# Attention with column sums of head pairs on four partition groups, three weight units split by DMA during the mixer, and values scaled three heads ahead

**Trace summary.** How to read it: one execution, slowest core, us unless ns; L and a number is a source line. 1 busy time by engine, 2 the same in 40 slices (tenths; PEclk the granted TensorE clock), 3 DMA queues, 4 the chain that set the end, 5 groups by cost and what they waited for, 6 DMA issues and landing times.

```text
span 370.7 us, 7790 instructions; the slowest of 8 cores (362.4 to 370.7 us)
## 1 busy us (share of the span) xinstructions
PE 299.2 (81%) x2464; PEld 269.2 (73%) x2464; DVE 261.2 (70%) x561; ACT 235.4 (64%) x599; POOL 50.8 (14%) x79
## 2 busy tenths in 40 slices
PE   0122405696999999999789998999799999999976
PEld 0111305585788888887789987999799999998866
DVE  4999899575566665561455565778997777769963
ACT  0899995364566665563455644399877887769500
POOL 0000000420111111000211202010334432000000
PEclk9999999989699999999969999999899999999989
DMA  7200000058747375661488885022469988613301
GB/s 192 75 1 0 0 0 4 4 127 239 182 125 228 104 225 168 170 174 56 114 198 229 236 191 116 2 59 57 83 118 228 233 199 197 140 57 116 113 0 60
DMA packets 17865, 44.66 MB, mean 120 GB/s; under 512 B 1952, under 2 KB 3104, under 8 KB 17824
## 3 DMA queue, kind: packets, MB, share of 16 engines
q0 software_dynamic: 9216, 16.78, 23.3%
q1 hardware_dynamic: 8608, 27.37, 22.6%
HBM read 43.62 MB, written 0.53 MB: 119 GB/s over the span
## 4 chain that ended last, share of the span: by engine, by line
PE 61%; ACT 17%; DVE 9%; issue 9%; DMA 2%; DVEq 0%; ACTq 0%; SPq 0%
PE psum L94 38%; PE psum L1129 9%; PE psum L907 4%; ACT m_z L497 4%; ACT m_angle L487 3%; PE psum L1148 3%; ACT e_v L1209 3%; ACT w_high L173 2%; PE psum L539 2%; PE psum L576 2%; DMA w_raw<-weights 1%; DVE t_v_scaled L830 1%; PE psum L886 1%; DVE e_v L1304 1%; PE psum L1093 1%
## 5 line engine op out<-in xcount | busy, mean ns | idle before, releaser
L1209 ACT ACTIVATE e_v<-e_second,e_first 128x128 f32<-128x128 f32 x224 | 68.6, 394 | 0.0
L1299 DVE SCALAR_TENSOR_TENSOR e_v<-e_v,e_tau 128x512 f32<-128x512 f32 x64 | 46.9, 749 | 14.2 <-ACT e_v L1209 13.8
L1129 PE MATMUL psum<-e_w,w_raw 128*128 128x258 f32 x224 | 54.9, 389 | 0.0
L220 POOL DMA_DIRECT2D d_low<-down_rows x32 | 28.0, 876 | 177.7 <-ACT d_low L214 177.7
L94 PE MATMUL psum<-x_high,w_high 128*128 128x258 f32 x176 | 52.3, 297 | 0.0
L94 PE MATMUL psum<-x_low,w_high 128*128 128x258 f32 x176 | 50.5, 287 | 0.0
L94 PE MATMUL psum<-x_high,w_low 128*128 128x258 f32 x176 | 50.3, 286 | 0.0
L178 DVE TENSOR_TENSOR w_low<-w_raw,w_high 128x1024 fp32r<-128x1024 f32 x34 | 41.5, 1225 | 11.9 <-ACT w_high L173 11.9
L1129 PEld LDWEIGHTS psum<-e_w,w_raw 128*128 128x128 f32 x224 | 41.2, 194 | 5.0
L173 ACT CAST w_high<-w_raw 128x1024 fp32r<-128x1024 f32 x34 | 35.4, 1046 | 8.0 <-DMA w_raw<-weights 7.0
L94 PE MATMUL psum<-x_high,d_high 128*128 128x258 f32 x128 | 40.3, 315 | 0.0
(11 more groups left out here) (230 smaller groups left out, 700.3 us busy)
## 6 DMA issues: line engine op xcount, KB each, us to landing
w_raw<-weights SPq DMA_DIRECT2D x50, 512.0 KB, 5.1
d_high<-down_rows POOLq DMA_DIRECT2D x32, 256.0 KB, 5.3
d_low<-down_rows POOLq DMA_DIRECT2D x32, 256.0 KB, 4.8
out<-tokens SPq DMA_DIRECT2D x4, 129.0 KB, 1.8
m_inputs<-mix SPq DMA_DIRECT2D x1, 259.0 KB, 2.8
e_keys<-keys SPq DMA_DIRECT2D x2, 128.0 KB, 4.3
constants<-consts SPq DMA_DIRECT2D x1, 96.5 KB, 2.6
```

Of the source, the lines that this page charges most:

```text
L220: pool.dma_start(self.L[:, c % self.SLOTS], self.source[c], accum_op=ALU.add).then_inc(self.lows[c % self.IN_FLIGHT], 16)
L1129: last = pe.matmul(o, stream.raw(u, part, f), self.WF[:, c % self.WS], start=start, stop=stop)
L1209: made = act.activation(self.V[:, i % self.VS, h, r], self.S2[:, y * KH + h], ACT.Identity, bias=self.S1[:, y * KH + h, rg * self.RG + r:r ...
L1299: dve.scalar_tensor_tensor(a, a, self.TAU[:, y * KH + h:y * KH + h + 1], a, ALU.is_ge, ALU.mult).then_inc(self.kept, 1)
```

**Timings so far.**

| | before |
|---|---|
| median of three runs | 371.76 us (370.4 to 372.74) |
| the profiled execution | 372.34 us |
| span of its slowest core (core 7) | 370.7 us |
| spans of the eight cores | 362.4 to 370.7 us |
| granted TensorE clock, cores 0 to 7 | 0.998, 0.995, 0.998, 0.986, 0.981, 0.989, 0.991, 0.968 |
| busy: PE, DVE, ACT, POOL | 81%, 70%, 64%, 14% |
| DMA | 44.66 MB, mean 120 GB/s |

**Reference program.**

```python
h = _L0_tok_ref(x, L0_tok_log_dt, L0_tok_log_w_real, L0_tok_w_imag, 512)     # 2 * Re(einsum(Cm, exp(dtA * l)))
h = jnp.concatenate([jnp.broadcast_to(cls_tok, (h.shape[0], 1, h.shape[2])), h], axis=1)
h = h + _L0_attn_ref(_layernorm(h, axis=-1), L0_attn_w_qkv, L0_attn_w_o)
h = h + _L0_ffn_ref(_layernorm(h, axis=-1), L0_ffn_Wq, L0_ffn_keys, L0_ffn_e_down, L0_ffn_e_up)

# in the attention:
scores = jnp.einsum('bhqd,bhkd->bhqk', q, k) / jnp.sqrt(jnp.float32(D_HEAD))
probs = jax.nn.softmax(scores, axis=-1)
values = jnp.einsum('bhqk,bhkd->bhkd', probs, v)    # v of a key, times the column sum of probs over the queries
out = jnp.einsum('bsf,fh->bsh', values, w_o)
```

**Patch.**

1. Column sums: heads are taken in pairs. The four matmuls of a pair (two heads, two query tiles) write to partitions 0-31, 32-63, 64-95 and 96-127 of the same bank; the inverse row sums are laid out 32 columns wide instead of 16. Everything that reads the sums now works on all 128 partitions, and the matrix that spreads a head's row adds up the four groups.
2. Weight units 2, 3 and 4: GpSimd issues a DMA of each straight to its high slot, ScalarE writes the negative to the low slot (at the head of its work in the mixer), and a second, accumulating DMA completes the low part. The raw loads of the other units start after the mixer's second `args` count. Units are split five ahead at the start instead of four; ScalarE's and VectorE's splits of units 2 and 3 beside the first norm are gone.
3. Value stage: three buffers instead of two for scaled values and their parts; they are scaled three heads ahead, column sums are spread four heads ahead, and the values of head h + 5 are projected behind the output of head h (before: h + 3).
4. The negatives of the down rows are made once a head from head 3 on, instead of every second head.

```diff
@@ -130,8 +130,8 @@
     EARLY = 3
-    READY = 4
     WHOLE = 2
+    READY = WHOLE + EARLY
     def __init__(self, core, source, sb):
@@ -139,53 +139,78 @@
         self.loaded = [core.sem(f"w_loaded{n}") for n in range(self.RAWS)]
-        self.highs, self.lows, self.used = core.sem("w_highs"), core.sem("w_lows"), core.sem("w_used")
+        self.early_highs = [core.sem(f"w_early_highs{n}") for n in range(self.EARLY)]
+        self.early_lows = [core.sem(f"w_early_lows{n}") for n in range(self.EARLY)]
+        self.negated, self.highs, self.lows, self.used = core.sems("w_", "negated highs lows used")
     def slots(self, sb, numbers):
...
+    def slot(self, u):
+        return (u - self.WHOLE) % self.SLOTS if u < U_UP else (u - LATE) % self.EARLY
+
     def nth(self, u):
-
-        n = u - self.WHOLE
-        return (n, n % self.SLOTS) if u < U_UP else (U_UP - self.WHOLE + u - LATE, (u - LATE) % self.EARLY)
+        return u - self.READY if u < U_UP else U_UP - self.READY + u - LATE
+
+    def raw_nth(self, u):
+        return u if u < self.WHOLE else u - self.EARLY
+
+    def raw_slot(self, u):
+        return self.raw_nth(u) % self.RAWS
+
+    def bring_early(self, pool):
+        for u in range(self.WHOLE, self.READY):
+            pool.dma_start(self.H[self.slot(u)][:, :], self.source[u]).then_inc(self.early_highs[self.slot(u)], 16)
+        for u in range(self.WHOLE, self.READY):
+            pool.wait_ge(self.negated, u - self.WHOLE + 1)
+            pool.dma_start(self.L[self.slot(u)][:, :], self.source[u], accum_op=ALU.add).then_inc(self.early_lows[self.slot(u)], 16)
+
+    def early_negative(self, act, u):
+        n = self.slot(u)
+        act.wait_ge(self.early_highs[n], 16)
+        act.activation(self.L[n][:, :], self.H[n][:, :].bitcast(F32), ACT.Copy, scale=-1.0).then_inc(self.negated, 1)
     def load(self, sp, u):
-        if u >= self.RAWS:
-
-            before = u - self.RAWS
-            if self.WHOLE <= before < U_UP or before >= LATE:
-                sp.wait_ge(self.lows, self.nth(before)[0] + 1)
+        n = self.raw_nth(u)
+        if n >= self.RAWS:
+            before = n - self.RAWS if n - self.RAWS < self.WHOLE else n - self.RAWS + self.EARLY
+            if self.READY <= before < U_UP or before >= LATE:
+                sp.wait_ge(self.lows, self.nth(before) + 1)
             else:
                 sp.wait_ge(self.used, before + 1)
-        sp.dma_start(self.RAW[:, u % self.RAWS], self.source[u]).then_inc(self.loaded[u % self.RAWS], 16)
+        sp.dma_start(self.RAW[:, self.raw_slot(u)], self.source[u]).then_inc(self.loaded[self.raw_slot(u)], 16)
...
     def high(self, act, u):
         self.wait_loaded(act, u)
-        slots = self.SLOTS if u < U_UP else self.EARLY
-        if u >= LATE and u - slots < LATE:
+        if u >= LATE:
             act.wait_ge(self.used, U_UP)
-        elif self.nth(u)[0] >= slots:
-            act.wait_ge(self.used, u - slots + 1)
-        act.copy(self.H[self.nth(u)[1]][:, :], self.RAW[:, u % self.RAWS]).then_inc(self.highs, 1)
-
-    def low(self, pool, u):
-        n, slot = self.nth(u)
-        pool.wait_ge(self.highs, n + 1)
-        pool.tensor_tensor(self.L[slot][:, :], self.RAW[:, u % self.RAWS], self.H[slot][:, :].bitcast(F32), ALU.subtract).then_inc(self.lows, 1)
+        elif u - self.WHOLE >= self.SLOTS:
+            act.wait_ge(self.used, u - self.SLOTS + 1)
+        act.copy(self.H[self.slot(u)][:, :], self.RAW[:, self.raw_slot(u)]).then_inc(self.highs, 1)
+
+    def low(self, dve, u):
+        dve.wait_ge(self.highs, self.nth(u) + 1)
+        n = self.slot(u)
+        dve.tensor_tensor(self.L[n][:, :], self.RAW[:, self.raw_slot(u)], self.H[n][:, :].bitcast(F32), ALU.subtract).then_inc(self.lows, 1)
@@ -469,6 +494,8 @@
         as_g = lambda ap: wide(ap.rearrange("p (g n) -> p g n", g=2)[:, :, :, None], [P, 2, NST, 2])
+        for u in range(stream.WHOLE, stream.READY):
+            stream.early_negative(act, u)
         act.wait_ge(self.args, 2)
@@ -506,7 +533,6 @@
             act.activation(a, a, ACT.Sin, scale=-TWO_PI).then_inc(self.rotations, 1)
-        stream.high(act, stream.WHOLE)
         self.place(act, act.copy, 0, range(self.QUAD // 2), self.mixed_act)
...
     def tensor(self, pe):
@@ -671,18 +697,21 @@
     VALS = 4
+    SUMS = 32
+    V_SLOTS = 3
+    FIRST_DOWN = 3
     def __init__(self, core, stream, down, norm, sb):
...
-        self.VS, self.VT = sb("t_v", [P, self.VALS, TP]), sb("t_v_scaled", [P, 2, TP])
-        self.VH, self.VL = (sb("t_" + n, [P, 2, TP], F32R) for n in ("vh", "vl"))
+        self.VS, self.VT = sb("t_v", [P, self.VALS, TP]), sb("t_v_scaled", [P, self.V_SLOTS, TP])
+        self.VH, self.VL = (sb("t_" + n, [P, self.V_SLOTS, TP], F32R) for n in ("vh", "vl"))
         self.CC = sb("t_sums", [P, TP])
...
         self.QMH, self.QML = (sb("t_" + n, [P, HEADS, HEADS], F32R) for n in ("class_qh", "class_ql"))
-        self.RW = sb("t_row_inverse", [P, TT, HEADS, HEADS])
+        self.RW = sb("t_row_inverse", [P, TT, HEADS, self.SUMS])
         self.NB, self.RS = (sb("t_" + n, [P, 3, 2]) for n in ("bias", "row_sum"))
@@ -695,13 +724,14 @@
     def gpsimd_set(self, pool):
-        pool.tensor_copy(self.SEL[:, :, :], wide(self.core.IDENT[:, 0:HEADS][:, :, None], [P, HEADS, P])).then_inc(self.sel, 1)
+        pool.tensor_copy(self.SEL[:, :, :], wide(self.core.FOLD[:, 0:HEADS][:, :, None], [P, HEADS, P])).then_inc(self.sel, 1)
         for t in (self.QMH, self.QML):
...
         for t in (self.CH, self.CL):
-            pool.memset(t[:, :].bitcast(F32), 0.0).then_inc(self.set, 1)
-        pool.memset(self.CE[:, T:TP], 0.0).then_inc(self.set, 1)
+            pool.memset(t[:, T:TP].bitcast(F32), 0.0).then_inc(self.set, 1)
+        for t in (self.CE, self.CM):
+            pool.memset(t[:, :], 0.0).then_inc(self.set, 1)
     def value_bank(self, i):
@@ -743,7 +773,7 @@
         def probability(h):
             if h >= 3:
-                act.wait_ge(self.col_done, h - 2)
+                act.wait_ge(self.col_done, (h - 3) // 2 + 1)
             for t in range(TT):
@@ -757,11 +787,11 @@
         def value_high(h):
             act.wait_ge(self.vt, h + 1)
-            if h >= 2:
-                act.wait_ge(stream.used, HEADS + h - 1)
-            act.copy(self.VH[:, h % 2], self.VT[:, h % 2]).then_inc(self.v_high, 1)
-
-        act.wait_ge(self.set, 6)
+            if h >= self.V_SLOTS:
+                act.wait_ge(stream.used, HEADS + h - self.V_SLOTS + 1)
+            act.copy(self.VH[:, h % self.V_SLOTS], self.VT[:, h % self.V_SLOTS]).then_inc(self.v_high, 1)
+
+        act.wait_ge(self.set, 7)
         query(0)
@@ -777,8 +807,8 @@
                 query(i + 1)
-            if i % 2 and i < HEADS - 1:
-                down.negative(act, i // 2)
+            if self.FIRST_DOWN <= i < HEADS - 1:
+                down.negative(act, i - self.FIRST_DOWN)
         value(0)
@@ -790,20 +820,24 @@
         act.wait_ge(self.sums, 1)
-        act.copy(self.CH[r, 0:T], self.CC[r, 0:T]).then_inc(self.sums_h, 1)
-        down.negative(act, HEADS // 2 - 1)
+        act.copy(self.CH[:, 0:T], self.CC[:, 0:T]).then_inc(self.sums_h, 1)
         value_high(0)
+        value_high(1)
+        value(4)
+        value_high(2)
+        value(5)
+        downs = iter(range(HEADS - 1 - self.FIRST_DOWN, down.SLOTS))
         for h in range(HEADS):
-            if h + 1 < HEADS:
-                value_high(h + 1)
-            if h % 2:
-                down.negative(act, HEADS // 2 + h // 2)
-            if h < 2:
-                value(h + 4)
             if HEADS + stream.SLOTS + h < U_UP:
                 stream.high(act, HEADS + stream.SLOTS + h)
-            if 3 <= h and h + 3 < HEADS:
-                value(h + 3)
+            if h + self.V_SLOTS < HEADS:
+                value_high(h + self.V_SLOTS)
+            if 1 <= h and h + 5 < HEADS:
+                value(h + 5)
+            if h % 2:
+                for c in downs:
+                    down.negative(act, c)
+                    break
     def vector(self, dve):
@@ -827,11 +861,14 @@
         def scale_values(h):
...
             dve.wait_ge(self.b_done, h + 1)
-            dve.tensor_tensor(self.VT[:, h % 2], self.VS[:, h % self.VALS], PS[:, self.BC + h % 2, 0:TP], ALU.mult).then_inc(self.vt, 1)
+            if h >= self.V_SLOTS:
+                dve.wait_ge(self.v_low, h - self.V_SLOTS + 1)
+            dve.tensor_tensor(self.VT[:, h % self.V_SLOTS], self.VS[:, h % self.VALS], PS[:, self.BC + h % 2, 0:TP], ALU.mult).then_inc(self.vt, 1)
         def value_low(h):
             dve.wait_ge(self.v_high, h + 1)
-            dve.tensor_tensor(self.VL[:, h % 2], self.VT[:, h % 2], self.VH[:, h % 2].bitcast(F32), ALU.subtract).then_inc(self.v_low, 1)
+            v = h % self.V_SLOTS
+            dve.tensor_tensor(self.VL[:, v], self.VT[:, v], self.VH[:, v].bitcast(F32), ALU.subtract).then_inc(self.v_low, 1)
@@ -859,19 +896,21 @@
         dve.wait_ge(self.class_inv, 1)
```

(91 more changed lines are left out.)

**Predicted.** The prediction took TensorE to bound the attention, short of work only where attention starts and values are scaled. It summed 371.8 - 4.2 - 5.5 - 8 + 1.5 = 355.6 us and forecast 357, range 350 to 363.5.

**After the run.** New time over old: 0.9428, so faster.

The changed kernel takes 350.85 us (median; 349.93 to 350.96) against 372.25 us for the kernel before on the same chip: a ratio of 0.9428, 95% interval 0.939 to 0.9466, so 5.7% faster. The profiled execution took 349.93 us; its spans are 343.4 to 348.3 us.

A forecast was written before the change was run, and what follows sets the result against it.

The forecast's parts named there:

- cores with little slow clock to win back: Whole kernel: some cores had little slow clock to regain, so the sum of 355.6 us was raised to 357.
- the term of the column sums: Column sums in the heads: overlapping column groups and fewer switches save about 5.5 us of the 15.5 for sixteen heads.
- only neighbours in the order would overlap: Column sums: a float32 matmul is two instructions on one group, so five steps of 0.24 us, 1.2 us a pair.
- Full overlap: Column sums: the bracketed case that all four groups of columns overlap, saving 11 us; without overlap, nothing.
- 6.5 us of waits: Value stage: scaling three heads ahead covers scale, round, subtract and saves 6.5 us of TensorE idle time.
- 1.5 us of slow clock: Value stage: 1.5 us saved from the TensorE clock, which was granted at 0.94 in both stretches.
- The new cost: Value stage: the split of a weight unit has less slack, priced at 1 us.
- two gaps around the output at 222 us: Value stage: about 3.5 us of TensorE idle time there, where scaling is one head ahead.
- 4.2 us won at the start of the heads: Start of the heads: unit 4's split waits for a late raw load; 2.7 us idle and 1.5 us slow clock saved.
- 1.5 lost in the mixer: Mixer: three negatives stand before ScalarE's first work and wait for 1.5 MB of DMA, adding an estimated 1.5 us.

**Why the prediction was right in direction, and where its terms were off.**

**The direction, and the likely size.** 357 us was forecast in a range of 350 to 363.5, and 350.85 was measured: inside, at the very edge. The terms added up to 355.6; to this 1.4 were added for cores with little slow clock to win back. The forecast gain was 14.8 us and the measured one 21.4; most of the difference is the term of the column sums.

**The main cause.** The largest part of the gain is that the four column-sum matmuls of a pair of heads run at the same time, because each writes to its own 32 partitions. With the four matmuls on one group of partitions, from the second pair on, and nothing else undone, the kernel took 360.2 us instead of 350.85. Eight instructions for a pair took 1.85 us on one group, 0.99 on two and 0.57 on four; sixteen heads at 0.97 us before were 15.5 us, eight pairs at 0.57 are 4.6: 10.9 us saved. Of this the groups give 1.28 us a pair, 10.2 in all, and the pairing the rest (two single heads took 1.94).

**The step that failed.** The prediction put column sums at 5.5 us. It took from the mixer that groups overlap, but argued that a float32 matmul is two instructions on the same group and so only neighbours in the order would overlap, five steps of 0.24 us or 1.2 us a pair (by these figures eight pairs save 5.9 us, not 5.5). The trace shows two steps. For one pair of the changed kernel:

```profile
L947 PE MATMUL psum<-t_exp,t_row_inverse x8: 380/392/404, 142.5 to 142.7; 128*32 128x257 f32 x8
L947 PE MATMUL psum<-t_exp,t_row_inverse x4: 404/404/404, 142.5 to 142.5; 128*32 128x257 f32 x4
142.72 0.40 PE L947 MATMUL psum<-t_exp,t_row_inverse 128*32 128x257 f32 x4
```

The first line is all eight instructions, the second those that start in the first 0.12 us, the third the other four: four instructions start within 0.02 us of each other, 7 ns apart, then the four others in the same way 0.24 us after the first (142.48 and 142.72 us). Full overlap, at 11 us, stood in the prediction as a case in brackets; put in the place of the 5.5, it makes the sum 350.1 us, 0.75 from the measured time. The mixer's 18 ns for each short matmul fitted both readings and could not decide between them. A guess made after the result, that a matmul whose group is busy holds back those behind it, fell too: with two groups the order 0, 0, 1, 1 took 353.48 us and 0, 1, 0, 1 took 353.81.

The Trainium skill, TensorE: Matmul & The Clock Gate, section Part 3: Packing small matmuls, states that tiles of the array overlap with starts about 4 ns apart, and gives 2.38 times for three column tiles. Here the starts of the four lie 7 ns apart, and four tiles gave 1.85 / 0.57 = 3.2 times, so the trace agrees with that mechanism, with 7 ns in place of 4. By that rule the full overlap would have been the likeliest case. The same section has matmuls start and end strictly in their order; the equal times of the two orders of groups leave open whether that held here.

**Values three heads ahead: the total right, its parts not.** The forecast was 6.5 us of waits and 1.5 us of slow clock, 8 in all. Putting back two buffers and one head of lead cost 7.6 us (358.45), and TensorE's waits on the low part of the values were back with 4.2 us in four gaps, up to 2.1 each. So the mechanism held: one head of lead is too short for the chain scale, round, subtract, and three are enough. The new cost was also seen: the split of a weight unit has less slack and TensorE waits for it 0.8 us, once (forecast: 1). That the eight negatives which left this stage caused the gain is ruled out: they stayed away in this run.

Two of the readings behind the total were wrong, one of the waits and one of the clock. The forecast added up 7.7 us of waits (2.9 and 1.3 us of idle time, and about 3.5 in two gaps around the output at 222 us) and took off 1 for the new cost. But the trace of the kernel before has 0.33 us at each of the two gaps, and two outputs run between them without a stop:

```profile
222.20 0.36 PE L94 MATMUL psum<-t_vh,w_high 128*128 128x258 f32 x1 [0.33 <-DVE t_vl L834]
225.85 0.36 PE L94 MATMUL psum<-t_vh,w_high 128*128 128x258 f32 x1 [0.33 <-DVE t_vl L834]
```

On that core (7) the recorded waits of the stage were 4.6 us in six gaps, on core 0, at full clock, 6.1 in eight. A stop also costs more than the gap that is recorded, as the ends of matmuls are modelled: the matmul at 222.20 starts 0.61 us after the one before it, where 0.12 is usual. So one part was counted too high and another too low, and that they met near the measured total is luck.

Slow clock was priced at 1.5 us. In the value stage half of the cores had it at 0.94 to 0.97 before (full on the others); in the changed kernel all eight have 1.00, and with one head of lead four are again at 0.94 to 0.97. These are full clock and a share of time at half, as a stretch of 12 matmuls shows: 2.92 us on core 7 before, where the same work takes 1.45 at the full clock. The engine had been idle for 2.9 us in the 21 us ahead of it. But it cost little: from the last column sum to the last output matmul the cores at full clock took 54.7 us before and those with slow clock at most 0.4 more, and with one head of lead 53.8 and at most 0.6 more. The changed kernel takes 47.4 us on every core, so cores that had the full clock all along won 7.3 us here.

**Weight units split by DMA: right in both signs, small in the sum.** Forecast: 4.2 us won at the start of the heads, 1.5 lost in the mixer. With the split put back on the engines the kernel took 352.77 us, 1.9 more, against a forecast net of 2.7; by the ratios to the kernel before it is 1.1 more, with intervals that overlap, so the sign is likely and the size rough. In the traces the stage from the last float32 matmul on weight unit 1 to the last column sum was 2.4 us longer without this part and the mixer 1.2 shorter. TensorE's longest wait at the start went from 3.3 to 0.9 us on the slowest cores, where another of 0.4 us came in. The mixer's last matmul comes 1.2 us later because the third of the early loads lands just before 12.4 us and ScalarE starts its copies 2 us late; it leads the chain from about 16.6 us to the mixer's end, and a wait of 0.6 us before that absorbed a part.

How much the wait at the start costs goes with the clock behind it. With the split put back, that stage took 71.5 us on the one core that kept the full clock and 74.0 to 75.1 on three cores at 0.83 to 0.88; in the changed kernel it is 69.8 to 70.9. In the kernel before it was 83.6 to 84.7 on the five cores at full clock and 87.1 on the slowest core, at 0.83.

**The rest.** The gains nearly add up: with the column sums of pairs alone the kernel took 358.62 us, 13.5 less than before; with the 7.6 and 1.9 us of the other two parts that is 23.0, where the whole change gave 21.4. Of the 13.5 us, 11.8 are in the heads' stage of the median core: 10.2 from the four groups and 1.6 more. The 1.6 fit the pairing: in the steady heads two heads took 10.3 us before, 9.9 with pairs on one group and 8.7 with pairs on four (median over the cores), so pairing gives 0.3 us a pair. Which part of it is the smaller number of changes between the two kinds of matmul no run isolates. The other 1.7 are in the value stage (0.7) and in how much the slowest core lies behind the median, and stay open.

**What to carry to other kernels.**

A float32 matmul with few output rows costs as much here as a full one: for 257 or 258 columns its two instructions took about 0.22 us each with 16, with 32 and with 128 output rows. If several are independent, let each write to another group of 32 partitions of the same bank and fold the groups in an operation that is there anyway (here the matrix that spreads a head's row): four took 0.57 us where one group took 1.85. Where a chain over three engines feeds each step of TensorE, compare its length with a step: one more step of lead costs a buffer, and three heads of lead were worth 7.6 us here. A DMA that takes work off busy engines still has to be placed where its landing holds nobody back.

**What was not expected of the hardware.**

- The two instructions of a float32 matmul do not limit the overlap to neighbours: on four groups the first instructions of all four matmuls start 7 ns apart, the second ones 0.24 us later; a pair takes 0.57 us.
- The order of the groups did not matter: with two groups, 0.99 us in turn and 1.00 us in a row, though matmuls that start together lie 6 to 7 ns apart in turn and 13 to 14 in a row.
- In the value stage, where TensorE waited for a chain over other engines, cores with a granted clock of 0.94 to 0.97 took at most 0.6 us longer than those at full clock, of some 54 us.
- The accumulating DMAs of 512 KB to the low parts took 13.1 us from issue to landing in the mixer, beside the raw loads (8.9 us there, and 5.3 over the whole run); as their data is needed only near 86 us, this cost nothing:

```profile
w_high<-weights POOLq DMA_DIRECT2D x3, 512.0 KB, 5.5
w_low<-weights POOLq DMA_DIRECT2D x3, 512.0 KB, 13.1
```
